# Relu and square of the channel-mix layers moved to ScalarE, and the key tokens mixed first with a signal of their own

### What does this kernel compute?

```python
x_prev = jnp.concatenate([jnp.zeros((B, 1, C), x.dtype), x[:, :-1, :]], axis=1)
xr = mu_r * x + (1.0 - mu_r) * x_prev
xk = mu_k * x + (1.0 - mu_k) * x_prev
r = jax.nn.sigmoid(jnp.einsum('btc,dc->btd', xr, W_r))
k = jnp.einsum('btc,dc->btd', xk, W_k)
k_act = jnp.square(jax.nn.relu(k))
out = r * jnp.einsum('btc,dc->btd', k_act, W_v)
...
x = x + 0.5 * _L1_ffn_ref(_layernorm(x, axis=-1), L1_ffn_W_r, L1_ffn_W_k, L1_ffn_W_v, L1_ffn_mu_r, L1_ffn_mu_k)
```

### What does the change do?

On ACT, each step now begins with the relu of the keys, then comes the copy of the transposed chunk, then the square, then the sigmoid as before. DVE and GpSimd no longer have these two operations. DVE mixes xk before xr, and each has a semaphore. The key product waits for xk alone, and the receptance product waits for xr. What waited for both before now waits for xr, the later one. (DVE's wait for the keys stays, though it does not read them any more.)

```diff
             def mix(n, slot):
                 dve.wait_ge(diff_ready, n + 1)
-                for m, mixed in enumerate((xr, xk)):
+                for m, mixed, ready in ((1, xk, xk_ready), (0, xr, xr_ready)):
                     for c in range(KC):
                         last = nc.vector.scalar_tensor_tensor(
                             mixed[:, slot, c, :], diff[:, c, :], mu[:, m, c:c + 1], xT[:, slot, c, 0:CHUNK], ALU.mult, ALU.add)
-                last.then_inc(mixed_ready, 1)
+                    last.then_inc(ready, 1)
...
             def step(n, slot, left):        # DVE
                 dve.wait_ge(k_done, n + 1)
-                dve.wait_ge(kact_ready, n + 1)
-                nc.vector.tensor_scalar(krelu[:, :, :], psK[:, :, :], 0.0, None, ALU.max).then_inc(krelu_ready, 1)
...
             def step(n, slot, left):        # GpSimd
-                pool.wait_ge(krelu_ready, n + 1)
-                pool.wait_ge(delta_ready, n + 1)
-                nc.gpsimd.tensor_tensor(kact[:, :, :], krelu[:, :, :], krelu[:, :, :], ALU.mult).then_inc(kact_ready, 1)
...
             def step(n, slot, left):        # ACT
+                act.wait_ge(k_done, n + 1)
+                act.wait_ge(kact_ready, n + 1)
+                nc.scalar.activation(krelu[:, :, :], psK[:, :, :], ACT.Relu).then_inc(krelu_ready, 1)
                 if left >= 1:
                     copy_transposed(n + 1, 1 - slot)
+                act.wait_ge(krelu_ready, n + 1)
+                act.wait_ge(delta_ready, n + 1)
+                nc.scalar.activation(kact[:, :, :], krelu[:, :, :], ACT.Square).then_inc(kact_ready, 1)
                 act.wait_ge(r_done, n + 1)
                 act.wait_ge(delta_ready, n + 1)
                 nc.scalar.activation(gate[:, :, :], psR[:, :, :], ACT.Sigmoid).then_inc(gate_ready, 1)
...
             def step(n, slot, left):        # PE
-                pe.wait_ge(mixed_ready, n + 2)
+                pe.wait_ge(xk_ready, n + 1)
                 for d in range(KC):
...
                 pe.wait_ge(gate_ready, n + 1)
+                pe.wait_ge(xr_ready, n + 2)
                 for t in range(CT):
```

More of the change, by code:

```diff
@@ L189, in channel_mix @@
         diff_ready = sem("diff_ready")
-        mixed_ready = sem("mixed_ready")
+        xk_ready = sem("xk_ready")
+        xr_ready = sem("xr_ready")
         r_done = sem("r_done")
@@ L294, in difference @@
                 pool.wait_ge(xT_ready, n + 2)
-                pool.wait_ge(mixed_ready, n + 1)
+                pool.wait_ge(xr_ready, n + 1)
                 nc.gpsimd.tensor_tensor(diff[:, :, :], xT[:, slot, :, 1:CHUNK + 1], xT[:, slot, :, 0:CHUNK], ALU.subtract).then_inc(diff_ready, 1)
             def step(n, slot, left):
-                pool.wait_ge(krelu_ready, n + 1)
-                pool.wait_ge(delta_ready, n + 1)
-                nc.gpsimd.tensor_tensor(kact[:, :, :], krelu[:, :, :], krelu[:, :, :], ALU.mult).then_inc(kact_ready, 1)
                 if left >= 1:
@@ L310, in _ @@
             pool.sem_inc(added, 2)
-            pool.sem_inc(mixed_ready, 1)
-            pool.sem_inc(kact_ready, 1)
+            pool.sem_inc(xr_ready, 1)
             pool.wait_ge(norm.half_set, 1)
@@ L325, in copy_transposed @@
                 act.wait_ge(transposed, n + 1)
-                act.wait_ge(mixed_ready, n + 1)
+                act.wait_ge(xr_ready, n + 1)
                 if slot == 0:
@@ L340, in _ @@
             act.sem_inc(gate_ready, 1)
+            act.sem_inc(kact_ready, 1)
             copy_transposed(0, 0)
```

### What did one profiled run look like?

The page is one execution under the profiler, slowest core; times in us unless marked ns, Lnnn a source line. Parts: engine busy times, 40 slices in busy tenths (PEclk is TensorE's granted clock), DMA queues, the critical chain, the costliest instruction groups (busy, mean ns, idle before and its releaser), DMA issues. The chain is left out here.

```text
span 3587.9 us, 109837 instructions
## 1 busy us (share of the span) xinstructions
PE 3200.2 (89%) x44034; PEld 1943.1 (54%) x44036; DVE 2503.4 (70%) x5307; ACT 2074.2 (58%) x3153; POOL 1105.7 (31%) x1378
## 2 busy tenths in 40 slices
PE   3695899999999999999999999999944978789978
PEld 1574555555655555655555655555523756444446
DVE  6412787888788788688878787878845128465567
ACT  2121487887588788578878767878821211344421
POOL 1522333333333333333333333333313335100015
PEclk7698999999999999999999999999976989899989
DMA  4333000000000000000000000000032340000001
GB/s 150 89 76 71 1 3 3 1 1 4 15 3 1 3 1 2 16 3 2 1 3 1 4 3 4 1 1 3 3 104 68 83 87 22 1 1 0 0 1 47
DMA packets 74529, 79.38 MB, mean 22 GB/s; under 512 B 14608, under 2 KB 69312, under 8 KB 74304
## 3 DMA queue, kind: packets, MB, share of 16 engines
q1 hardware_dynamic: 62080, 60.08, 5.4%
q0 software_dynamic: 12288, 17.05, 2.9%
HBM read 51.68 MB, written 29.62 MB: 23 GB/s over the span
## 5 line engine op out<-in xcount | busy, mean ns | idle before, releaser
L1055 PE MATMUL at_logits<-at_k_hi,at_q_hi 128*128 128x512 f16 x2048 | 781.5, 382 | 28.9 <-issue 15.9
L933 ACT ACTIVATE at_p_full<-at_logits,at_nmax,at_iscale 128x1024 f32<-128x1024 f32 x512 | 617.8, 1207 | 301.2 <-DVE at_nmax L669 296.1
L1055 PE MATMUL at_logits<-at_k_lo,at_q_hi 128*128 128x512 f16 x2048 | 776.9, 379 | 0.0
L1055 PE MATMUL at_logits<-at_k_hi,at_q_lo 128*128 128x512 f16 x2048 | 776.7, 379 | 0.0
L874 POOL TENSOR_TENSOR at_q_lo<-at_q_full,at_q_hi 128x256 f16<-128x256 f32 x512 | 344.4, 673 | 1160.0 <-DVE at_q_hi L658 1155.7
L682 DVE SCALAR_TENSOR_TENSOR at_p_lo<-at_p_full,at_rsum,at_p_hi 128x1024 f16<-128x1024 f32 x512 | 657.0, 1283 | 8.5 <-ACT at_p_hi L939 6.8
L939 ACT ACTIVATE at_p_hi<-at_p_full,at_rsum 128x1024 f16<-128x1024 f32 x512 | 597.7, 1167 | 11.8 <-DVE at_rsum L677 11.8
L943 ACT COPY at_a<-at_mixed 128x512 f32 (+1 forms) x1024 | 544.5, 586 | 13.6 <-PE at_mixed L1071 13.6
L664 DVE TENSOR_REDUCE at_top<-at_logits 128x1 f32<-128x512 f32 x512 | 353.2, 690 | 210.3 <-PE at_logits L1055 176.0
L1067 PEld LDWEIGHTS at_mixed<-at_wp_hi,at_p_hi 64*128 64x128 f16 x8192 | 357.6, 95 | 235.5 <-ACT at_a L943 184.7
L1067 PE MATMUL at_mixed<-at_wp_hi,at_p_hi 64*128 64x64 f16 x8192 | 418.0, 191 | 14.9 <-ACT at_a L943 11.6
(11 more groups left out here) (269 smaller groups left out, 4419.8 us busy)
## 6 DMA issues: line engine op xcount, KB each, us to landing
moe_x_wdown<-in_W_down SPq DMA_DIRECT2D x16, 640.0 KB
rows_scratch<-moe_r_rows SPq DMA_DIRECT2D x2, 4224.0 KB, 15.0
moe_x_wup<-in_W_up SPq DMA_DIRECT2D x8, 682.0 KB, 5.1
moe_r_x<-in_x SPq DMA_DIRECT2D x8, 512.0 KB, 9.5
at_x<-x_scratch SPq DMA_DIRECT2D x4, 1024.0 KB, 5.4
x_scratch<-at_x SPq DMA_DIRECT2D x32, 128.0 KB, 1.7
moe_r_x<-x_scratch SPq DMA_DIRECT2D x8, 512.0 KB, 9.0
last_x_residual<-x_scratch SPq DMA_DIRECT2D x8, 512.0 KB, 8.9
```

The lines of the kernel that those rows point to most:

```text
L933: nc.scalar.activation(p_full[:, slot % 2, :], psL[:, slot % 2, :], ACT.Exp, bias=nmax[:, slot:slot + 1], scale=iscale[:, 0:1], accum_out= ...
L1055: last = nc.tensor.matmul(psL[:, slot % 2, keys], left[:, slot, c, :], right[:, c, keys], start=k == 0, stop=k == 5)
```

### How long did it take before?

| | us |
|---|---|
| median of three runs | 3587.18 |
| the profiled execution | 3589.68 |
| its span | 3587.9 |
| PE busy | 3200.2 |
| DVE busy | 2503.4 |
| ACT busy | 2074.2 |
| GpSimd busy | 1105.7 |

### What did the forecast say?

DVE was taken to pace the channel-mix calls, then PE at 11.48 us per chunk. Per call 1.33, 0.63 and five times 1.09 us give 7.4 us, for two calls 14.8 us: 3572.4 us, range 3569 to 3579.

### What happened to the run time?

Change in run time: -0.60%.

The kernel after took 3566.53 us against 3587.47 us, medians of four runs each: ratio 0.9940, interval 0.9923 to 0.9957. It is faster by 20.9 us. The forecast was 3572.4 us with a range from 3569 to 3579, so the direction was right, and the time came out 2.5 us under the range.

What follows compares the result with a forecast made beforehand.

Steps and rivals of the forecast that it cites:

- GpSimd's two operations standing in the way of the normalisation: Channel-mix calls: square and difference, 1.94 us each on GpSimd, run beside DVE's normalisation, making it 4.99 us.
- DVE is late for two reasons, the relu and the stretched normalisation: Channel-mix chunks: a relu of about 1.2 us stands ahead of the normalisation, which takes 4.99 us beside GpSimd.
- the 1.1 us of the forecast: Normalisation of four tiles on DVE: about 1.1 us without GpSimd's square and difference beside it, against 4.99 us.
- PE then sets the pace: Channel-mix calls after the change: PE bounds each chunk at 11.48 us, against a 12.57 us period before.
- The last handover of each call: Last handover between chunks in each channel-mix call: counted as no gain.
- The starts: Start of each channel-mix call: first key product 1.33 us earlier, and the first handover gains 0.63 us.
- the earlier first key product: Start of each channel-mix call: the key tokens are made first, so the first key product starts 1.33 us earlier.
- The next interval: First handover of each channel-mix call, after the first key product: a gain of 0.63 us.
- The risks that were named: Channel-mix chunks: function table reloads take back up to about 3 us; or PE's clock falls to 0.78, whole about 3613 us.
- the 3 us that reloads were to cost: ACT in the channel-mix calls: a function table reloaded around the square in every chunk takes back up to about 3 us.

### Why was the prediction right in direction and short in size?

The names of the profile are used here: DVE is VectorE, ACT is ScalarE, PE is TensorE. A step is the time from one key product to the next in the steady part of a channel-mix call.

**The main cause of the 20.9 us is that the square left GpSimd.** With the square alone moved to ACT the kernel took 3569.92 us against 3587.92, 18.0 us less, and its step fell from 12.57 to 11.22 us, as in the full change. With the full change but the square back on GpSimd it took 3580.32 us against 3588.34, and the step was 12.57 us again. The 2.9 us between 18.0 and 20.9 are not separated from noise: the intervals of the two ratios, 0.9934 to 0.9968 and 0.9923 to 0.9957, overlap.

**What was removed.** Before, DVE and GpSimd formed a ring, in which each piece of work waits for the one before it and the last lets the first of the next chunk go: square 1.94 us, difference 1.94 us, the last tile of the normalisation, mixing, statistics, update, addition to the residual 2.36 us, then the next square, 12.57 us from square to square. The forecast saw parts of this ring (GpSimd's two operations standing in the way of the normalisation), but took the key product, relu, normalisation and mixing for what set the pace. The chain of waits, which follows the work that ended last back through what released it, prints it so for the kernel before (start us, us, what; where the dots stand behind the "issue", the normalisation of 4.99 us follows from 3512.47):

```profile
3507.59 3.71 PE mix_psK L359 x8
...
3511.33 0.03 DVE mix_krelu L261
3511.36 1.11 issue
...
3517.46 1.32 DVE mix_xr L254 x2
3518.78 1.34 DVE mix_xk L254 x2
3520.12 0.04 issue
3520.16 3.71 PE mix_psK L359 x8
```

That reading fell in one run: with only the statistics put behind the update, and GpSimd's root behind the addition, the step fell to 12.11 us, though neither stands on that printed chain. The chain enters the normalisation at its start, from the relu; its end was set by GpSimd, whose difference ended at 3516.99 us of the span, 0.47 us before the last tile did.

**The step "DVE is late for two reasons, the relu and the stretched normalisation" failed.** The relu counted for nothing. With the full change but the relu left on DVE the kernel took 3568.12 us against 3588.34, ratio 0.9948, and had the same step of 11.22 us; with the square on GpSimd and the key tokens first it took 3580.32 us with the relu on ACT and 3580.77 us with it on DVE, both at 12.57 us a step. GpSimd's two operations counted, but mainly not through the stretch. The mixing reads the difference and has to wait for it in any case: after the change it started 0.04 us behind it. Before, it started 0.39 us behind the end of the difference (3517.38 against 3516.99), behind the last tile. So the stretch lengthened the ring by some 0.35 us, an estimate from these two traces, and without it the ring would still have been about 12.2 us, more than the 11.22 us that PE needs. What made DVE late was that the difference itself came late, in line behind the addition and the square. No run removes the stretch alone. Without GpSimd beside it the normalisation took 1.38 us, not the 1.1 us of the forecast.

**The key tokens first, with a signal of their own, do not shorten the steady step.** Alone, without the two moves, they left it at 12.57 us and the kernel took 3580.77 us against 3588.34. The order and the signal were not tried apart. Of the 9.1 us by which its profiled span is shorter, 3.0 us lie outside the two calls, in code that is the same. The other 6.2 us lie at the starts and ends of the calls: the first key product starts 1.3 us earlier in the second call and 0.5 us in the first, the interval to the next one is 1.9 us shorter in the second call (14.73 to 12.84 us) and 0.6 us in the first, the first steady step is 12.04 us in place of 12.57, the last 11.32 in place of 11.62.

**"PE then sets the pace": right, but the term was mis-sized.** In the profiled step relu, copy and square ended 3.0 us behind the keys and the key tokens were ready at 5.6 us, where the forecast had 3.2 and 5.6. The forecast took 11.48 us per chunk, PE's busy time in a step that still had a gap, and so 1.09 us of gain. The step is 11.22 us, a gain of 1.35 us. A key product that starts after a gap shows 3.71 us on the chain, one that follows the value product directly 3.43 us: the gap costs its idle time and 0.28 us of start-up. Over ten such handovers this is 2.7 us of the miss. The last handover of each call, counted as nothing, gave 0.40 us (11.62 to 11.22), 0.8 us for both.

**The starts were mis-sized in both directions.** The forecast gave 1.33 us to each call for the earlier first key product. The second call had 1.32 us, the profiled first call none: there the second chunk's data and statistics came later, and the normalisation beside the difference began 13.40 us into the call and not 11.93. The next interval was to give 0.63 us; it gave 0.81 and 1.82 us. Of the latter 1.0 us is the clock: the first key product of the second call took 6.33 us at a granted clock of 0.58 before, and 5.29 us at 0.69 after. In sum the starts gave 3.95 us where the forecast had 3.92; that they agree is luck.

**A part was no term at all.** The linear attention, whose code is the same, took 399.29 us before and 397.08 us after in the profiled executions, and 0.86 us was gained ahead of the first call. Both are within what untouched stretches did from run to run: the linear attention had between 396.95 and 399.39 us in eight profiled kernels. With them, 3.1 of the 21.3 us of span are not shown to belong to the change. So the miss adds up: the forecast had 14.8 us, 2.7 us more came from the steps, 0.8 us from the last handovers and 3.1 us from outside the calls, less 0.1 us at the ends of the calls. Without the 3.1 us the time would have been about 3569 us, an estimate, at the lower edge of the range.

**The risks that were named did not come.** ACT loaded a function table once per call, before the sigmoid, with relu and square as without them (1.28 us, while PE went on without a gap in the kernel after). So the 3 us that reloads were to cost are shown by no run. The Trainium skill, "ScalarE: Activation LUTs", section "Table sets: the hidden batching unit", says that cheap functions such as relu and copy are in every set; this trace agrees, and shows the same for the square beside the sigmoid. PE without a gap kept its granted clock of 1.00 through the 67.30 us from key product 1 to 7.

**Why the normalisation stretches.** One tile took 0.40 us at best and 2.07 us at most before, and in the run with the square back on GpSimd up to 2.52 us, always with GpSimd running beside it. Four tiles took 4.99 us beside two operations of 1.94 us, and 1.38 us where the last of them began 0.16 us before the difference did. The Trainium skill, "SBUF — State Buffer", section "SBUF: two separate sides", calls the port pair that DVE and GpSimd share an exclusive lock, held for a whole instruction; the traces agree: a tile that met a GpSimd operation of 1.94 us took 1.98 us and ended 0.15 us behind it, and the tile that had begun before the difference took 0.41 us.

### What carries over to other kernels?

When DVE and GpSimd work on the same chunk, follow the GpSimd operations from one chunk to the next as a ring of its own: what it waits for before each of them, and which DVE operations stand between. The chain of waits prints one path and counts a stretched DVE operation as work, so such a ring can hide inside it; where it binds, moving one GpSimd operation to an engine with free time gave the whole shorter step here, and an earlier signal none of it. The stretch of the DVE operation catches the eye, but what binds can be the GpSimd result that the next DVE operation reads. And when a gap of PE closes, count the start-up of the matmuls behind it as well as the idle time.

### What was not expected of the hardware?

The first key product of the second call is longer when it starts later. The four kernels that mix the receptance tokens first had 6.32 to 6.34 us for it (the kernel before, the two moves without the new order, the square alone moved, the statistics behind the update), and the four that mix the key tokens first had 5.14 to 5.29 us. In windows of busy time with the granted clock (PEclk), the kernel before, then the kernel after:

```profile
3480.29:3486.62 6.33, 6.33 (x10) 2.71 (x11) 1.72 (x9) 0.00 (x0) 1.01 (x1) 0.58 0.00 0
```

```profile
3467.80:3473.09 5.29, 5.29 (x10) 2.34 (x11) 3.04 (x11) 0.00 (x0) 1.01 (x1) 0.69 0.00 0
```

The product of time and clock is the same, 3.7 us, so the work is the same and the clock makes the difference. Both begin at the lower of TensorE's two levels (0.50, 1.2 GHz, in the first 1.7 us of each) and end at the upper (1.00, 2.4 GHz, in windows that begin at 3486.00 us in the kernel before and at 3471.50 us in the kernel after). Ahead of them PE made transposes and then waited, 5.72 us in the kernel after and 7.05 us in the kernel before. In the first call there is no such order (5.08 to 6.53 us in eight kernels, both extremes with the receptance tokens first). So 1.0 us of the gain in the second call goes with the earlier start; that the start is its cause is not shown, and other delays were not tried.
